# A vision tower with attention and experts: another order inside the head slot, and a re-ordered first stage

## The diff under test

In a slot, ACT writes the high part of the turned P (`turned`) ahead of L's high part instead of behind it, and DVE writes its low part ahead of the masked maximum instead of behind L's low part. In the first stage the expert units come with the first 8 chunks of the table, the 18 parts of W_o one by one with the chunks after, and part of the first image's embedding with the last 7 chunks; the units' loads go out two ahead, the first two by SP and the others by ACT. The empty rows go out in 36 transfers by ACT, one in each slot of the first three steps, instead of 64 by SP.

```diff
 # SP
             load_x(At(0, 0))
+            unit_loads(sp, 0, 0, 0)
+            unit_loads(sp, 1, 0, 0)
+            for k in range(WCHUNKS):
                 load_wte(k)
+                if k == 4:
+                    sp.wait_ge(pt_done, 17)
+                    for r, lo, hi in ((raw, 0, 128), (raw2, 128, E)):
...
-            sp.wait_ge(fill_ready, 1)
-            def empty_slots(first, last):
-                for k in range(first, last):
-                    sp.dma_start(BUF[k * CHUNK:(k + 1) * CHUNK, :].rearrange("(p r) c -> p r c", p=R), empty[:]
-                                 ).then_inc(empty_out, 16)
...
-                if isinstance(at.t, int) and at.t < 2:
-                    third = -(-CHUNKS // 3)
-                    empty_slots((at.t + 1) * third, min((at.t + 2) * third, CHUNKS))
 # PE
-            pe.wait_ge(u2_lo, PER_EXPERT)
-            for s in TOK_SLOTS[:-4]:
-                tok(At(0, 0), s)
+            for k in range(WCHUNKS):
+                if k < PER_EXPERT:
+                    unit13(k, k % 2)
+                    unit2(k, k % 2)
+                elif k < PER_EXPERT + 3 * PAIRS:
+                    wo_part(k - PER_EXPERT)
+                wte_sum(k)
+                n = k - (WCHUNKS - len(TOK_SLOTS[:-4]))
+                if n >= 0:
+                    tok(At(0, 0), TOK_SLOTS[n])
 # ACT
             for v in range(PER_EXPERT):
                 unit13(v, 0, v, 0)
                 unit2(v, v % 2, 0, v // 2)
+                if v + 2 < PER_EXPERT:
+                    unit_loads(sc, v % 2, v // 2 + 1, 0)
+            for n in range(9):
+                align(At(0, 0), n)
+            for n in range(3 * PAIRS):
+                sc.wait_ge(pt_done, 18 + n)
+                sc.activation(wo[:, 0, n, :], banks[:, n % 2, 0:E], ACT.Copy, scale=WOS).then_inc(pt_act, 1)
...
+            def fill(first, last):
+                dst = BUF[first * CHUNK:last * CHUNK, :].rearrange("(k p r) c -> p k (r c)", p=R, r=5)
+                src = empty[:].rearrange("p (o r) c -> p o (r c)", o=1).to_broadcast([R, last - first, 5 * ROW])
+                sc.dma_start(dst, src).then_inc(empty_out, 16)
...
                 for s in range(HEADS):
+                    n = HEADS * (at.t + 1) + s
+                    if n < FILLS:
+                        fill(n * CHUNKS // FILLS, (n + 1) * CHUNKS // FILLS)
+                    turned(at, s - 4, main if s >= 4 else prev)
                     if (main if s < HEADS - 1 else nxt):
                         high_l(*head_at(at, s + 1))
-                    turned(at, s - 4, main if s >= 4 else prev)
 # DVE
-            for v in range(PER_EXPERT):
-                unit13(v, 0, v, 0)
-                unit2(v, v % 2, 0, v // 2)
-                for _ in range(2):
-                    wte_rows()
-            while wte_next[0] < WCHUNKS:
+            for k in range(WCHUNKS):
                 wte_rows()
+                n = k - PER_EXPERT
+                if k < PER_EXPERT:
+                    unit13(k, 0, k, 0)
+                    unit2(k, k % 2, 0, k // 2)
+                elif n < 3 * PAIRS:
+                    ve.wait_ge(pt_act, 11 + n)
+                    ve.scalar_tensor_tensor(out=wo[:, 1, n, :], in0=banks[:, n % 2, 0:E], scalar=WOS, in1=wo[:, 0, n, :],
+                                            op0=ALU.mult, op1=ALU.subtract).then_inc(pt_dve, 1)
...
                         ve.reciprocal(rinv[:, h_ % 4, :], sums[:, h_ % 4, :]).then_inc(r_ready, 1)
+                    turned(at, s - 4, main if s >= 4 else prev)
                     if soft:
                         masked_max(a, h)
                     if (main if s < HEADS - 1 else nxt):
                         low_l(*head_at(at, s + 1))
-                    turned(at, s - 4, main if s >= 4 else prev)
```

More of the change, by code:

```diff
@@ L57 @@
 WROWS = 14
+FILLS = 36
 WCHUNKS = VOCAB // 128 // WROWS
@@ L356, in over_chunks, with unit_loads @@
                 chunk(c, k % 2, k // 2, e, e % 2, nxt, e < EXPERTS - 1)
+        def unit_loads(eng, pc, i, e):
+            rows13 = w13[bass.ds(e, 1), bass.ds((2 * i + pc) * 128, 128), :]
+            eng.dma_start(r13[:, pc, 0:E], rows13.rearrange("o p e -> (o p) e")).then_inc(r13_in[pc], 16)
+            rows13 = w13[bass.ds(e, 1), bass.ds((2 * i + pc) * 128, 128), 128:E]
+            eng.dma_start(r13[:, pc, E:256], rows13.rearrange("o p e -> (o p) e")).then_inc(r13_in[pc], 16)
+            block2 = w2[bass.ds(e, 1), pc * 96:pc * 96 + 96, bass.ds(i * 128, 128)]
+            eng.dma_start(r2[:, pc, :], block2.rearrange("o p h -> (o p) h")).then_inc(r13_in[pc], 16)
         @block.sync
@@ L382, in load_unit @@
             def load_unit(v, pc, i, e):
[L384 to L392, removed]
+                wait_first(sp, u13_done, v - 1)
+                wait_first(sp, u2_done, v - 1)
+                unit_loads(sp, pc, i, e)
             sp.dma_start(small[0:EXPERTS, 0, 0:E], gate_w).then_inc(small_in, 16)
@@ L404, in _ @@
             load_x(At(0, 0))
[L405 to L418, removed]
-                load_wte(k)
+            unit_loads(sp, 0, 0, 0)
+            unit_loads(sp, 1, 0, 0)
+            for k in range(WCHUNKS):
+                load_wte(k)
+                if k == 4:
+                    sp.wait_ge(pt_done, 17)
+                    for r, lo, hi in ((raw, 0, 128), (raw2, 128, E)):
+                        src = W_o[lo:hi, :].rearrange("p (h e) -> p h e", h=HEADS)
+                        for col, a, b in ((0, 0, 128), (HEADS * 128, 128, E)):
+                            sp.dma_start(r[:, col:col + HEADS * (b - a)].rearrange("p (h e) -> p h e", h=HEADS), src[:, :, a:b]
+                                         ).then_inc(wo_in, 16)
                 if k == WCHUNKS // 2:
@@ L508, in wte_sum, with wo_part @@
                     pe.matmul(pSTG[0:R, 0:E], ones32[:], wpart[:, n % 2, :], start=(n == 0), stop=False, skip_group_check=True).then_inc(w_sum, 1)
[L511 to L521, removed]
+            def wo_part(n):
+                if n == 0:
+                    pe.wait_ge(wo_in, 64)
+                q, k = n // 3, n % 3
+                pe.wait_ge(pt_dve, n) if n >= 2 else pe.wait_ge(pt_act, 10)
+                bank = banks[:, n % 2, 0:E]
+                for r, lo, hi in ((raw, 0, 128), (raw2, 128, E)):
+                    part = 2 * q + k if k < 2 else HEADS + q
+                    mm = pe.transpose(bank[:, lo:hi], r[:, part * 128:part * 128 + 128], id32[0:hi - lo, 0:hi - lo])
+                mm.then_inc(pt_done, 1)
             def gu(c_count, pc, pe_, k):
@@ L555, in unit2 @@
                 pe.transpose(prep[:, 0:96], r2[:, pc, :], id32[0:96, 0:96]).then_inc(u2_done, 1)
[L558 to L565, removed]
             def tok(at, s):
@@ L705, in step @@
                         mm.then_inc(lg_done, 1)
-            pe.wait_ge(u2_lo, PER_EXPERT)
-            for s in TOK_SLOTS[:-4]:
-                tok(At(0, 0), s)
+            for k in range(WCHUNKS):
[8 more added lines that the diff above has]
+                    tok(At(0, 0), TOK_SLOTS[n])
+            pe.wait_ge(w_in[WCHUNKS % 3], 16 * (WCHUNKS // 3 + 1))
+            pe.matmul(pSTG[0:R, 0:E], ones32[0:WREST, :], stream[0:WREST, WCHUNKS % 3, 0:E], start=False, stop=True, skip_group_check=True).then_inc(w_sum, 1)
             over_steps(pe, step)
@@ L774, in _ @@
                 sc.activation(wtok[:, q, :], banks[0:96, q % 2, 0:E], ACT.Copy).then_inc(pt_act, 1)
-            for n in range(3 * PAIRS):
-                sc.wait_ge(pt_done, 18 + n)
-                sc.activation(wo[:, 0, n, :], banks[:, n % 2, 0:E], ACT.Copy, scale=WOS).then_inc(pt_act, 1)
             def unit13(v, pe_, blk, e):
@@ L802, in align @@
                 sc.activation(dst, src, ACT.Copy).then_inc(x_al, 1)
-            for n in range(9):
-                align(At(0, 0), n)
             for v in range(PER_EXPERT):
@@ L814, in _ @@
             sc.wait_ge(pt_dve, 1)
+            sc.wait_ge(fill_ready, 1)
+            def fill(first, last):
+                dst = BUF[first * CHUNK:last * CHUNK, :].rearrange("(k p r) c -> p k (r c)", p=R, r=5)
+                src = empty[:].rearrange("p (o r) c -> p o (r c)", o=1).to_broadcast([R, last - first, 5 * ROW])
+                sc.dma_start(dst, src).then_inc(empty_out, 16)
             def high_l(at, h):
@@ L969, in unit2 @@
                                         op0=ALU.mult, op1=ALU.subtract).then_inc(u2_lo, 1)
-            for v in range(PER_EXPERT):
-                unit13(v, 0, v, 0)
-                unit2(v, v % 2, 0, v // 2)
-                for _ in range(2):
-                    wte_rows()
-            while wte_next[0] < WCHUNKS:
-                wte_rows()
+            for k in range(WCHUNKS):
+                wte_rows()
+                n = k - PER_EXPERT
[6 more added lines that the diff above has]
+                                            op0=ALU.mult, op1=ALU.subtract).then_inc(pt_dve, 1)
             ve.wait_ge(pt_act, 2 + 8 + 3 * PAIRS + 1)
@@ L1327, in step @@
```

(2 more changed lines are left out.)

## The program it belongs to

```python
h = patchify(x) @ W.T + b                                   # 64 x 196 x 192
# attention
xn = layernorm(layernorm(h)) * ln_w
Q = xn[:, None] * W_qk[None, :, None]                       # 12 heads
attn = softmax(where(causal, Q @ Q.T / sqrt(192), -inf))
Vv = xn - mean(wte, axis=0)                                 # wte: 50257 x 192
out = (attn @ Vv) / arange(1, 197)[:, None]
h = h + heads_side_by_side(out) @ W_o.T
# experts, on layernorm(h)
top_p, top_i = top_k(softmax(xf @ gate_w.T), 2)
buf = scatter(xf, slot of each token in its experts, cap)   # 8 x 3920 rows
z = rmsnorm(2 * buf) * norm_w
g, u = split(z @ w13.T)
y = buf + (silu(g) * u) @ w2.T
h = h + weighted sum of the tokens' two y rows
```

## Baseline

| what | value |
|---|---|
| time, median of 3 | 3576.87 us (3576.86 to 3577.56) |
| the profiled execution: its time / its span | 3575.49 us / 3573.7 us |
| granted TensorE clock, mean | 0.977 |
| PE busy | 3356.2 us (94%) |
| DVE busy | 2891.3 us (81%) |
| ACT busy | 2667.4 us (75%) |
| POOL busy | 2185.3 us (61%) |
| chain that ended last, by engine | DVE 36%, ACT 25%, PE 24%, issue 8% |

### One profiled run, no edit

How to read it: one execution, slowest core, us unless ns; L and a number is a source line. 1 busy time by engine, 2 the same in 40 slices (tenths; PEclk the granted TensorE clock), 3 DMA queues, 4 the chain that set the end, 5 groups by cost and what they waited for, 6 DMA issues and landing times.

```text
span 3573.7 us, 97578 instructions
## 1 busy us (share of the span) xinstructions
PE 3356.2 (94%) x34016; PEld 2775.8 (78%) x34016; DVE 2891.3 (81%) x10984; ACT 2667.4 (75%) x8160; POOL 2185.3 (61%) x3873
## 2 busy tenths in 40 slices
PE   3479999999999999999999999999987999999998
PEld 2258888888888888888888888888875666666665
DVE  4459999999999999999999999999984455445443
ACT  1049888888898888888888888888864555555554
POOL 0015666666666666666666666666655666666667
PEclk8679999999999999999999999999998999999999
DMA  6574112112112121121121121121103344444333
GB/s 215 210 278 148 38 39 56 38 40 55 38 43 52 39 49 46 38 54 41 38 57 38 39 56 38 41 54 38 30 12 76 58 68 68 69 68 70 60 55 40
DMA packets 275936, 231.49 MB, mean 65 GB/s; under 512 B 86281, under 2 KB 261818, under 8 KB 271866
## 3 DMA queue, kind: packets, MB, share of 16 engines
q1 hardware_dynamic: 180218, 185.84, 19.3%
q0 software_dynamic: 95232, 39.41, 7.6%
HBM read 151.57 MB, written 77.97 MB: 64 GB/s over the span
## 4 chain that ended last, share of the span: by engine, by line
DVE 36%; ACT 25%; PE 24%; issue 8%; POOL 3%; DMA 2%; SPq 2%; POOLq 0%; DVEq 0%; ACTq 0%
PE banks L531 13%; ACT P L841 7%; PE banks L734 6%; DVE banks L986 6%; DVE L L1000 5%; DVE PT L1008 4%; ACT L L822 4%; ACT X L802 4%; DVE L L997 3%; ACT OT L847 3%; DVE OT L1170 2%; DVE nm L986 2%; DVE OT L1167 2%; ACT OT L849 2%; POOL out L1368 2%
## 5 line engine op out<-in xcount | busy, mean ns | idle before, releaser
L1284 POOL TENSOR_SCALAR P<-P,rinv,nreg 98x98 f32<-98x98 f32 (+1 forms) x1536 | 824.9, 545 | 635.3 <-DVE rinv L1025 629.4
L841 ACT ACTIVATE P<-banks,nm 98x98 f32<-98x98 f32 (+1 forms) x1536 | 570.7, 377 | 198.6 <-DVE nm L986 197.2
L1368 POOL DMA_INDIRECT out<-stream,desti x256 | 484.8, 1894 | 260.3 <-ACT stream L922 184.4
L595 PE MATMUL banks<-XT,L 128*98 128x98 f16 (+1 forms) x7680 | 642.6, 231 | 1.5 <-DVE L L1000 1.1
L639 PE MATMUL banks<-wo,OT 128*98 128x192 f16 x6912 | 634.0, 246 | 5.0 <-DVE OT L1170 4.8
L822 ACT ACTIVATE L<-xT,q 128x196 f16<-128x196 f32 x1536 | 618.5, 453 | 9.3
L639 PEld LDWEIGHTS banks<-wo,OT 128*98 128x98 f16 x6912 | 609.2, 125 | 20.4 <-DVE OT L1170 6.4
L531 PE MATMUL banks<-zT,w13t 128*128 128x490 f16 x2560 | 566.7, 370 | 12.7 <-DVE w2t L968 11.6
L577 PE MATMUL banks<-wtok,X 96*98 96x192 f32 x2048 | 544.5, 375 | 0.7 <-DVE hbuf L1069 0.7
L595 PEld LDWEIGHTS banks<-XT,L 128*98 128x98 f16 x7680 | 516.4, 125 | 28.4 <-DVE L L1000 2.4
L1194 DVE TENSOR_TENSOR raw<-banks,raw 128x490 f32<-128x490 f32 x256 | 171.3, 669 | 335.8 <-ACT raw L882 327.9
(11 more groups left out here) (195 smaller groups left out, 6074.0 us busy)
## 6 DMA issues: line engine op xcount, KB each, us to landing
X<-x SPq DMA_DIRECT2D x384, 189.0 KB, 4.1
stream<-L_attn_wte SPq DMA_DIRECT2D x28, 1344.0 KB, 7.9
BUF<-empty SPq DMA_DIRECT2D x64, 375.2 KB
rows<-BUF SPq DMA_DIRECT2D x64, 294.0 KB
out<-hout SPq DMA_DIRECT2D x64, 147.0 KB
r<-L_ffn_w SPq DMA_DIRECT2D x64, 96.0 KB, 2.1
rows<-BUF SPq DMA_DIRECT2D x64, 81.2 KB
BUF<-zrow,sloti POOLq DMA_INDIRECT x256, 2.6
```

Of the source, the lines that this page charges most:

```text
L595: mm = pe.matmul(o, Lh[:, lp, s], XT[:, at.par, part, ab, 0:cols], start=(n == 0), stop=(n == 4))
L841: sc.activation(P[:, h % 4, cols], banks[0:R, h % 2, cols], ACT.Exp, bias=nm[:, h % 2, half:half + 1], scale=-1.0, accum_out=sums[:, h % 4 ...
L1284: po.tensor_scalar(P[:, h % 4, cols], P[:, h % 4, cols], rinv[:, h % 4, half:half + 1], nreg[:, half:half + 1], ALU.mult, ALU.mult).then_i ...
L1368: po.indirect_dma_start(res, bass.IndirectOffsetOnAxis(ap=desti[0:size, pc, m, :], axis=0), yout[0:size, pc, m, :], None, bounds_check=N - ...
```

## Forecast, written ahead of the run

It took waits on expert-weight loads and empty rows to bound the first 330 us, and PE (98.95 of 100 us busy) the steady part. First stage 40 + 15 - 10 = 45 us less, slot order 0: 3577 - 45 = 3532 us, range 3508 to 3566.

## Timing with the edit

Slower: a run takes 5.5% more time than it did.

The changed kernel took 3771.1 us (3762.34 to 3784.69, 4 runs) against 3577.22 us, a ratio of 1.0549 (95% interval 1.053 to 1.0568): 194 us slower, where 45 us less were forecast. The profiled executions took 3575.49 and 3762.34 us.

The account below looks back on a forecast made before the run.

Parts of the forecast that it names:

- The slot's order: Steady part: the new order on DVE and ACT was expected to nearly cancel, 0 us.
- DVE's wait for ACT and the later maximum: Steady slots: DVE stands until PE turned a head and ACT copied it; maximum and L come about 0.5 us later.
- PE's 1% of idle time: Steady part: PE busy 98.95 of 100 us, so a new order can give back only some 24 us over 2,400.
- a stall of 0.07 us a slot: Steady slots: DVE, with 2.6% of slack, stalls that much more than it can absorb over 768 slots, 54 us.
- the strongest way to the slower side: Whole kernel: DVE stalls and ACT's issues of a whole microsecond add 54 + 14 us, about 3600 us; slower: 10%.
- The wait of PE's turn for DVE's P^T: Steady part: the wait the new order aims at, 1.9 us in 368 us, 12 us over the images.
- The first stage: Start of the kernel, first 330 us: 40 + 15 - 10 = 45 us less.
- streaming part: Sums over the vocabulary table: 28 chunks at 5 us instead of some 6.4, about 40 us less.
- that of the empty rows: First steps: about 15 of 25 us come back; ACT's issue of 24 parts costs 0.4 us a slot, 10 us.

## Looking back

### Why the prediction was wrong

**The slot's order, said to come out at 0, was the step that failed; it cost 217 us.** With the new first stage alone and the old order on both engines the kernel took 3553.68 us, the changed kernel 3771.1 us. I had put DVE's wait for ACT and the later maximum at about as much as PE's 1% of idle time. The main cause is a loop between ACT and DVE that DVE's new order closes: ACT's exponential, the rest of ACT's slot, its high P^T, DVE's low P^T, DVE's maximum, and the next exponential. In a slot where such a round was read in the changed kernel's chain it took 3.67 us; that slot took 3.18 us on average before and 3.66 us after. A second loop goes through PE's scores and projection, 6.37 us for two slots in the changed kernel. Putting only the maximum back ahead of DVE's P^T took the time from 3771.1 to 3598.99 us: 172 of the 217 us. What the other 45 us are spent on stays open. With ACT's order put back and DVE's kept, ACT's L is in the loop as well, and the kernel took 4159.16 us: on the new first stage DVE's order alone costs 605 us, and ACT's new order, which takes L out of the loop, gives 388 us of it back.

**The measure that I used, spare share of busy time, was the wrong one.** DVE was busy 97.4 of 100 us and ACT 88, and I priced the risk as a stall of 0.07 us a slot (3600 us as the strongest way to the slower side, still 171 us short). Measured it is 217 us over 768 slots, 0.28 us a slot. But a slot costs the longest loop of dependences around it, whatever each engine's busy share. With ACT's copies of patches cut to 2 of their 14 rows (the other 12 are left out), 3.3 us less of ACT's work for an image, the changed kernel became 1.66 us a step faster, although ACT was idle 16 of 100 us. The other half was not paid back; in the stretch that was read, the chain of that run passes through PE's loop, 6.49 us for two slots.

**That a reordering can gain at most PE's idle 1%, 24 us, was sound, and says nothing of what it can lose.** The wait of PE's turn for DVE's P^T did vanish from the changed kernel's waits, and it had been worth 1.9 us in 368.

**ACT's order I did not look at by itself.** With DVE's order put back and ACT's kept the kernel took 3666.33 us, 113 us more than with both old: ACT's L then waits for PE's turn, DVE's P^T for L, and the next turn for that P^T, 2.76 us from turn to turn where it was read, and the shortest slots grew from 2.29 and 2.68 to 2.95 and 2.91 us. The wait for a turn that I had named for DVE is worse on ACT, since L could be computed long before.

**The first stage, forecast at 45 us less, gave 22 us by itself.** Its streaming part was forecast at 40 us and gave 49 us up to the mean of the table (217.6 to 168.3 us). The forecast had 6.4 us a chunk falling to 5; from DVE's first sum of a chunk to its last the traces have 7.1 us before (19.3 to 211.9 us, 27 intervals) and 5.4 us in the changed kernel (19.6 to 164.6 us), so both figures were low and their difference about right. The mis-sized term is that of the empty rows: I had 15 us back and 10 us charged for their issue by ACT, 5 us won on balance. Measured, 25 us of the 49 were lost again between the mean and the experts. With the rows sent by SP, as before the change, only 4 us were lost, and the kernel took 3533.31 us, 44.9 us less than before. The image's load that took 5.1 us to land there took 16.3 us with the rows sent by ACT. The Trainium skill, in "Trainium Kernel Development and Optimization", Key Constraints, says that transfers issued from SP, ACT and POOL run on the same 16 DMA engines and interleave, and that issuing from several saves only issue time. The trace agrees: from 168 to 216 us ACT's queue, with the rows, had 69.9% of the 16 engines' time and SP's queue, with the images' loads, 8.8%, and nothing was won by the second queue. How the 20 us between the two runs divide between the late load, ACT's time for issuing, and the size of the transfers is open.

**The experts' stage was left alone, as taken for granted:** 870.5 us before, 870.6 us after.

### What to carry to other kernels

In a software pipeline of in-order engines, before moving an operation within a slot, write down each loop that its waits close (who waits in this slot for something that another engine makes in this same slot) and add up the loop by durations from the rows; the slot cannot be shorter than that, even where every engine has idle time. An operation that depends on this slot's work of another engine goes behind those that do not, above all behind the one that the other engine waits for next: here the maximum and ACT's L. A bulk transfer issued beside the first loads of a stage can cost more than it hides, so look at the loads' time to landing when it moves to another queue.

### What the runs showed of the hardware

DVE's low part of L on 64 partitions (64x196), one operation of fixed shape, took 0.57 us in some places and 0.42 us in others: 0.541 us on average before, 0.423 us in the changed kernel. In the run with ACT's new order and DVE's old one it starts at 1005.00 us and takes 0.57 us, with POOL's scaling of P running beside it; in the changed kernel it starts at 1003.86 us, after POOL's scaling had ended at 1003.64 us, and takes 0.42 us. L's other part went the opposite way, from 0.433 to 0.508 us on average, so what an operation of DVE costs depended on where POOL's fell. From 300 to 2500 us of the kernel before, the low part on 64 partitions took 0.571 us in the 349 cases in which the scaling, and nothing else of POOL, was already running when it started, and 0.425 us in the 58 in which nothing of POOL ran beside it; in the changed kernel the latter were 479, at 0.422 us. Not every overlap cost time: where DVE's operation fell beside POOL's small operations on the statistics alone it took 0.42 us too. The Trainium skill, in "SBUF — State Buffer", Who interferes with whom, says that a DVE instruction with two inputs in SBUF contends with a GpSimd instruction that reads SBUF. This one has its two inputs, x^T and L's high part, in SBUF, so for the scaling the trace agrees with the rule; no run here took POOL's operation away, and the price of a moved operation on DVE is therefore itself only known once its new neighbour is.
